# Fills, late loads and most of x issued inside the main part; twelve counts raised instead of all; modulation chain first in the setup

**Profile.** One profiled execution on the slowest core, in us unless ns is written; L12 is line 12 of the kernel. 1 busy time (PEld: TensorE's weight loads), 2 busy tenths in 40 slices (PEclk: granted clock), 3 DMA queues, 4 the chain that ended last, 5 costly groups with the idle time before them and its releaser, 6 DMA issues. The chain is left out here.

```text
span 1464.2 us, 17650 instructions
## 1 busy us (share of the span) xinstructions
PE 1110.0 (76%) x4972; PEld 550.3 (38%) x4973; DVE 1004.2 (69%) x1387; ACT 809.0 (55%) x1527; POOL 489.0 (33%) x290
## 2 busy tenths in 40 slices
PE   1246777889898888989888888989788575477852
PEld 0122343444444344444434444444333222255531
DVE  2048989889898888989898888989883430322222
ACT  0156665677786777777676767768643233122210
POOL 2025464334343433434343433434330070100026
PEclk8559977889898898989899998989796555599985
DMA  9400000000000000000000000000000010011113
GB/s 313 179 0 1 0 22 16 8 23 1 23 2 20 14 8 22 0 22 0 22 9 13 20 2 22 0 22 4 18 16 8 23 49 3 14 36 39 39 42 94
DMA packets 54642, 42.91 MB, mean 29 GB/s; under 512 B 8258, under 2 KB 48722, under 8 KB 54610
## 3 DMA queue, kind: packets, MB, share of 16 engines
q1 hardware_dynamic: 52562, 38.34, 9.0%
q0 software_dynamic: 2048, 4.20, 1.0%
HBM read 12.23 MB, written 17.30 MB: 20 GB/s over the span
## 5 line engine op out<-in xcount | busy, mean ns | idle before, releaser
L573 POOL TENSOR_TENSOR H<-H,c_s 128x1024 f32<-128x1024 f32 x128 | 317.8, 2499 | 398.3 <-DVE H L845 398.3
L1051 PE MATMUL bank<-H,ident 128*128 128x512 f32 x512 | 282.9, 685 | 12.8 <-POOL H L573 12.5
L845 DVE TENSOR_TENSOR_SCAN H<-dA,H 128x2048 f32<-128x2048 f32 x64 | 285.4, 4460 | 0.2
L642 ACT ACTIVATE dA<-dt_s,zero,a_neg 128x255 f32<-128x255 f32 x512 | 260.2, 588 | 12.6 <-DVE dt_s L974 12.1
L631 ACT ACTIVATE PT<-bank,zero 128x512 f32<-128x512 f32 x256 | 175.1, 684 | 122.5 <-PE bank L1083 120.6
L857 DVE TENSOR_REDUCE mx<-bank 128x2 f32<-128x512 f32 x256 | 175.2, 684 | 73.9 <-PE bank L1070 70.4
L838 DVE TENSOR_TENSOR H<-u_s,bank 128x512 f32<-128x512 f32 x256 | 160.8, 678 | 10.9 <-PE bank L1051 6.6
L1083 PE MATMUL bank<-stack 51*128 51x256 bf16 x512 | 111.1, 302 | 58.9 <-ACT PT L631 45.6
L1051 PEld LDWEIGHTS bank<-H,ident 128*128 128x128 f32 x512 | 105.8, 222 | 121.3 <-issue 99.5
L1070 PE MATMUL bank<-stack 48*128 48x256 bf16 x512 | 108.9, 296 | 35.3 <-DVE mx L857 35.0
L1036 PE MATMUL bank<-bc,pick 96*128 96x256 bf16 x512 | 101.0, 286 | 33.1 <-DVE H L838 26.8
(11 more groups left out here) (217 smaller groups left out, 1539.9 us busy)
## 6 DMA issues: line engine op xcount, KB each, us to landing
stack<-qk_p SPq DMA_DIRECT2D x384, 32.0 KB
sorted_x<-xf_all SPq DMA_DIRECT2D x10, 512.0 KB
sorted_y<-xf_all SPq DMA_DIRECT2D x10, 512.0 KB
dA<-sorted_x SPq DMA_DIRECT2D x40, 64.0 KB, 1.8
sorted_y<-dA SPq DMA_DIRECT2D x40, 64.0 KB, 1.6
x_all<-in_x SPq DMA_DIRECT2D x1, 2048.0 KB
w<-in_w SPq DMA_DIRECT2D x1, 2048.0 KB
out<-y_s SPq DMA_DIRECT2D x16, 128.0 KB, 1.7
```

The source lines that it names most:

```text
L573: tt(h, h, c.to_broadcast([P, NH, 2, T]), ALU.mult).then_inc(S["hc"], 1)
L642: last = nc.scalar.activation(dA[g % 2][:, j * U + n, 1:T], dt_u[:, j, 1:T], ACT.Exp, bias=zero[:], scale=a_neg[:, j, unit * U + n:unit * ...
L845: nc.vector.tensor_tensor_scan(flat, dA[g % 2][:].rearrange("p z t -> p (z t)"), flat, 0.0, ALU.mult, ALU.add).then_inc(S["scan"], 1)
L1051: last = mm(yb[:], ident[:], Hv[g % 2][:, :, n], start=g == 0 and n == 0, stop=g == NU - 1 and n == U - 1)
```

**Old kernel.**

| what | value |
|---|---|
| time, median of 3 runs (lowest to highest) | 1466.76 us (1462.26 to 1467.46) |
| the profiled execution's own time | 1466.13 us |
| its span | 1464.2 us |
| busy PE / DVE / ACT / POOL | 1110.0 / 1004.2 / 809.0 / 489.0 us |
| bytes moved by DMA | 42.91 MB |
| mean granted TensorE clock | 0.825 of full speed |

**Task.**

```python
mod = (_silu(c) @ wmod).reshape(16, 6, 1, 128)
sa, ca, ga, sb, cb, gb = (mod[:, 0], mod[:, 1], ..., mod[:, 5])
ga = (2 * (ga >= 0) - 1) * jnp.maximum(jnp.abs(ga), 0.25)      # gb the same
h = _layernorm(x) * (1 + ca) + sa
x = x + ga * ssm(h)          # in-projection, conv of 4 taps, scan over 256 steps, 16 states, out-projection
h = _layernorm(x) * (1 + cb) + sb
x = x + gb * ffn(h)          # 16-head attention, then 8 experts with top-1 routing
```

**Patch.** Counts that a setup event or the second half of the program needs above zero are the only ones raised (twelve, by TensorE at the head of its setup; `count` adds 2 for these alone). The zero fills, the loads of `w_proj`, the experts' weights and batches 4 to 15 of x move from the setup to the head of the main part's SyncE stream. Three loads (`cT`, `w_mod`, `a_log`) come first, with a semaphore of their own, and the modulation chain on ScalarE, VectorE and TensorE goes ahead of the diagonals and the tap products.

```diff
+    FIRST = 4
...
+        first_loads = [(cT[:], io["cT"]), (w_mod, io["w_mod"]), (a_log[:], io["a_log"])]
+        loads = [(w_conv[:], io["w_conv"]), (w_inT[:], io["w_inT"]), (x_all[:, 0:FIRST], io["x"][0:FIRST].rearrange("b d t -> d b t")),
...
+        late_loads = [(x_all[:, FIRST:], io["x"][FIRST:].rearrange("b d t -> d b t")), (w1[:], io["w1"].rearrange("e d h -> d e h")), (w2[:], io["w2"].rearrange("e (c p) d -> p e c d", p=P))]
...
+            event(name)
+            raised[name] = 2
+        raised["tokc"] = 2
+
+        def start_counts(eng):
+
+            for name, value in raised.items():
+                eng.sem_inc(S[name], value)
...
             def _(sp):
+                for tile, src in first_loads:
+                    sp.dma_start(tile, src).then_inc(s_first, 16)
                 for tile, src in loads:
                     sp.dma_start(tile, src).then_inc(s_load, 16)
-                sp.wait_ge(s_const, 1)
-                for tile, src in head_loads:
-                    sp.dma_start(tile, src).then_inc(s_late, 16)
-                for tile, src in late_loads:
-                    sp.dma_start(tile, src).then_inc(s_late, 16)
-
-                for table in (sorted_x, sorted_y):
-                    rows = table.rearrange("(p r) d -> p (r d)", p=P)
-                    for k in range(0, ROWS // P * D, len_zeros):
-                        sp.dma_start(rows[:, k:k + len_zeros], zeros).then_inc(s_late, 16)
                 sp.wait_ge(s_load, 16 * len(loads))
...
             def _(act):
...
-                act.wait_ge(s_load, 16 * len(loads))
+                act.wait_ge(s_first, 16 * len(first_loads))
                 act.wait_ge(s_const, CONSTS)
...
             def _(dve):
...
-                dve.wait_ge(s_load, 16 * len(loads))
+                dve.wait_ge(s_first, 16 * len(first_loads))
                 link(nc.vector.tensor_scalar(c_tmp[:, 0], cT[:], LEAST, None, ALU.max))
...
+                dve.wait_ge(s_load, 16 * len(loads))
+                dve.wait_ge(s_const, CONSTS)
                 for j in range(NH):
+                    for tap in range(TAPS):
+                        last = nc.vector.tensor_scalar(H[0][:, j * TAPS + tap, 0:P], ident[:], w_conv[:, j, tap:tap + 1], None, ALU.mult)
+                last.then_inc(s_diag, 1)
...
             def _(pe):
+                start_counts(pe)
                 pe.wait_ge(s_mod, 2)
...
+                pe.wait_ge(s_diag, 1)
+                for j in range(NH):
+                    last = nc.tensor.matmul(ring[j][:], mean_d[:], H[0][:, j * TAPS:(j + 1) * TAPS, 0:P], start=True, stop=True)
+                last.then_inc(s_tap, 1)
...
-                return times(eng, turn, per[name]) + (shift * per[name] + k + 2)
+                return times(eng, turn, per[name]) + (shift * per[name] + k + raised.get(name, 0))
...
         with nc.Block() as block:
             @block.sync
             def _(sp):
-                start_counts(sp)
-
-        with nc.Block() as block:
-            @block.sync
-            def _(sp):
+                sp.wait_ge(s_const, 1)
+                for tile, src in head_loads:
+                    sp.dma_start(tile, src).then_inc(s_late, 16)
+                for tile, src in late_loads:
+                    sp.dma_start(tile, src).then_inc(s_late, 16)
+
+                for table in (sorted_x, sorted_y):
+                    rows = table.rearrange("(p r) d -> p (r d)", p=P)
+                    for k in range(0, ROWS // P * D, len_zeros):
+                        sp.dma_start(rows[:, k:k + len_zeros], zeros).then_inc(s_late, 16)
+
                 def turn(k, d, p, prep, scan, query, maxi, weigh):
```

More of the change, by code:

```diff
@@ L68, in adaln_block @@
         S = {}
+        raised = {}
         def event(name, times=1):
@@ L192, in adaln_block @@
         s_load = ctx.enter_context(nc.semaphore("s_load"))
+        s_first = ctx.enter_context(nc.semaphore("s_first"))
         s_late = ctx.enter_context(nc.semaphore("s_late"))
@@ L199, in adaln_block @@
         s_tap = ctx.enter_context(nc.semaphore("s_tap"))
-        loads = [(x_all[:], io["x"].rearrange("b d t -> d b t")), (w_inT[:], io["w_inT"]), (w_conv[:], io["w_conv"]),
+        first_loads = [(cT[:], io["cT"]), (w_mod, io["w_mod"]), (a_log[:], io["a_log"])]
+        loads = [(w_conv[:], io["w_conv"]), (w_inT[:], io["w_inT"]), (x_all[:, 0:FIRST], io["x"][0:FIRST].rearrange("b d t -> d b t")),
                  (b_conv[:], io["b_conv"]), (w_dbl[:], io["w_dbl"]), (w_dtT[96:96 + R], io["w_dtT"]),
-                 (b_dt[:], io["b_dt"]), (a_log[:], io["a_log"]), (skip[:], io["skip"]), (rms_w[:], io["rms_w"]),
+                 (b_dt[:], io["b_dt"]), (skip[:], io["skip"]), (rms_w[:], io["rms_w"]),
                  (w_outT[:], io["w_outT"]), (ln[:], io["ln"]), (w_q[:], io["w_q"]), (w_k[:], io["w_k"]), (w_v[:], io["w_v"]),
-                 (gate_w[:], io["gate_w"]), (gate_b[:], io["gate_b"]), (cT[:], io["cT"]),
-                 (w_mod, io["w_mod"])]
+                 (gate_w[:], io["gate_w"]), (gate_b[:], io["gate_b"])]
         head_loads = []
@@ L212, in adaln_block @@
                 head_loads.append((w_proj[row:row + DK], io["w_proj"].rearrange("(g s j v) d -> s j v g d", s=2, j=QUAD, v=DK)[s, j]))
-        late_loads = [(w1[:], io["w1"].rearrange("e d h -> d e h")), (w2[:], io["w2"].rearrange("e (c p) d -> p e c d", p=P))]
+        late_loads = [(x_all[:, FIRST:], io["x"][FIRST:].rearrange("b d t -> d b t")), (w1[:], io["w1"].rearrange("e d h -> d e h")), (w2[:], io["w2"].rearrange("e (c p) d -> p e c d", p=P))]
         len_zeros = 4 * T
@@ L218, in adaln_block @@
         assert ROWS // P * D % len_zeros == 0
+        for tag in ("ln1", "rms", "ln2", "at", "mo"):
+            for step in ("cen", "sq", "var", "ln", "rs", "n"):
+                event(f"{tag}_{step}")
+        for name, times in (
+                ("h1", 1), ("xz_x", 1), ("conv", 1), ("xz_z", 1), ("z", 1), ("cut", 1), ("sig_a", 1),
+                ("sig_b", 1), ("sig", 1), ("silu", 1), ("dbl", 1), ("rank", 1), ("bc_read", 1), ("bc", 1), ("dtp", 1),
+                ("softp_m", 1), ("softp_a", 1), ("softp_b", 1), ("softp", 1), ("dt", 1), ("u", 1),
+                ("dec", 2 * NU), ("clamp", NU), ("Bb", 2 * NU), ("Bused", 2 * NU), ("Cb", 2 * NU), ("Cc", 2 * NU),
+                ("scan", NU), ("hc", 2 * NU), ("sum", 2 * NU),
+                ("yraw", 1), ("rms_add", 1), ("yout", 1), ("mix", 1), ("x1", 1), ("h2", 1), ("hn", 1), ("qk", 1), ("hi", 1),
+                ("r1", 1), ("mid", 1), ("lo", 1), ("v", 1), ("vc", 1),
+                ("smax", FILLS), ("mx", FILLS), ("mxT", 1), ("mxp", 1),
+                ("st", FILLS), ("pt", FILLS), ("pv", NHD // QUAD), ("vs", 1), ("den", 1), ("inv", 1), ("div", 1),
+                ("proj", 1), ("x2", 1), ("fin", 1), ("xf", 1), ("tok", 1), ("tokc", 1),
+                ("mod1", 1), ("mod2", 1), ("mod3", 1), ("bc_hi", 1), ("bc_mid", 1), ("bc_rest", 1), ("max_hi", 1),
+                ("max_rest", 1), ("max_mid", 1), ("inv_ln", 1)):
+            event(name, times)
+        for name in ("e_turned", "e_xt", "e_up", "e_gelu", "e_ht", "e_htc", "e_down", "e_y",
+                     "f_turned", "f_gate", "f_out"):
+            event(name)
[4 more added lines that the diff above has]
+                eng.sem_inc(S[name], value)
         with nc.Block() as block:
@@ L331, in _ @@
                     nc.vector.tensor_scalar(mods[:, m], mods[:, m], 1.0, None, ALU.add)
-                dve.wait_ge(s_tap, 1)
+                dve.wait_ge(s_load, 16 * len(loads))
+                dve.wait_ge(s_const, CONSTS)
                 for j in range(NH):
-                    nc.vector.scalar_tensor_tensor(w_tap[:, j], ring[j][:].rearrange("p (a c) -> p a c", c=P), float(D),
-                                                   w_inT[:, j * P:(j + 1) * P].rearrange("p (a c) -> p a c", a=1).to_broadcast([P, TAPS, P]),
-                                                   ALU.mult, ALU.mult)
+                    for tap in range(TAPS):
+                        last = nc.vector.tensor_scalar(H[0][:, j * TAPS + tap, 0:P], ident[:], w_conv[:, j, tap:tap + 1], None, ALU.mult)
+                last.then_inc(s_diag, 1)
                 for k, m in enumerate((2, 5)):
@@ L344, in _ @@
                     link(nc.vector.tensor_tensor(mods[:, m], c_tmp[:, 2], mods_abs[:, k], ALU.mult))
+                dve.wait_ge(s_tap, 1)
+                for j in range(NH):
+                    nc.vector.scalar_tensor_tensor(w_tap[:, j], ring[j][:].rearrange("p (a c) -> p a c", c=P), float(D),
+                                                   w_inT[:, j * P:(j + 1) * P].rearrange("p (a c) -> p a c", a=1).to_broadcast([P, TAPS, P]),
+                                                   ALU.mult, ALU.mult)
             @block.tensor
             def _(pe):
[L348 to L351, removed]
+                start_counts(pe)
                 pe.wait_ge(s_mod, 2)
@@ L356, in _ @@
                 last.then_inc(s_setup, 1)
```

(10 more changed lines are left out.)

**Forecast.** Nothing that computes bounds the stretch before the main part; SyncE's issue and count-raising block do. Opening at 21.5 instead of 56.8 us saves 35.3 us, against 0 to 5 us charged for moved traffic: 1432 us, range 1423 to 1442.

**After the run.** Change in run time: -2.3%.

The kernel after takes 1430.72 us (median of 4 runs, 1427.6 to 1433.04) against 1466.09 us (median of 4 runs) of the kernel before beside it: 35.4 us less, a ratio of 0.9765 with a 95% interval of 0.9743 to 0.9787.

The account below looks back on a forecast made before the run.

Parts of the forecast that it names:

- the setup's end was set by SyncE's queue and not by anything that computes: Ahead of the main part: SyncE issuing zero fills (20.44 and 12.81 us) holds the setup block open until 49.00 us.
- the 7.8 us ahead of the opening were the block that raises the counts: Between SyncE's last issue and the main part: SyncE's own block raising every count by two, with its end, 7.8 us.
- an opening at about 21.5 us would follow from a setup that ends at 20 to 21 us: Start of the main part: the setup's chain opens it at about 21.5 us instead of 56.8, saving 35.3 us.
- the loads were put at 12 to 14 us: Setup: loads land at about 12 to 14 us (14.19 before), set by issuing nineteen small loads, not x.
- the modulation chain was to go under loads and matmuls: Setup: the 3.6 us modulation chain between tap products and setup's end goes under the loads and matmuls.
- its terms: Setup's end: loads at 12 to 14 us, diagonals up to 16.11 us, four matmuls 3.78 us, tap products 1.28 us.
- the 3.6 us of modulation behind the tap products: Setup before the change: modulation chain between the tap products and the setup's end, put at 3.6 us.
- 0 to 5 us would be lost under the moved traffic: First turns of the main part: some 16 MB of moved traffic slows code fetches, charged 0 to 5 us.
- The rival: Unrolled first turns: traffic starves code fetches, shifts engine order in the loop, loses 45 us or more; slower 0.03.
- a TensorE clock that has idled less may give something back: First turns: a TensorE clock that has idled less may give back the 0 to 5 us charged for code fetches.

**Why the prediction was right in its total, and where its steps missed.**

The main cause: the main part could not open until SyncE had issued all fills and late loads and had then raised every count. Now it issues them behind the opening, and only twelve counts are raised, by TensorE and under the loads. The first matmul of the main part, its opening, moved from 56.83 to 22.09 us, 34.74 of the 35.4 us that the time fell by, and the stretch behind it stayed as long (1407.4 and 1406.6 us). Of the 34.74 us, 23.55 are the issue that went on behind the setup's own end (to 49.00 us, against 25.45 us on VectorE), 7.53 what lay between that and the opening (7.83 us, now 0.30), and 3.66 that the setup itself ends earlier (at 21.79 us). With the issue of fills and late loads alone put back into the setup the main part opened at 49.89 us and the kernel took 1461.15 us; with only the raising of all counts put back the main part opened at 29.38 us and the kernel took 1439.38 us.

- That the setup's end was set by SyncE's queue and not by anything that computes: right. With the issue of fills and late loads back in the setup, VectorE was done at 21.79 us, and the main part opened only 0.49 us after the last fill had been issued at 49.40 us, with fills still landing.
- That the 7.8 us ahead of the opening were the block that raises the counts: right. With that block back and no fill ahead of it the opening came 7.29 us later, and the trace has SyncE's 112 increments 63 ns apart, 7.0 us in all. Draining fills have no part in it.
- That an opening at about 21.5 us would follow from a setup that ends at 20 to 21 us: nearly, 22.09 and 21.79 us, but by luck, from two misses that cancel. First, the loads were put at 12 to 14 us, set by the issue of nineteen small loads and not by x. They had landed by 10.99 us in the kernel with the diagonals and their matmuls ahead of the modulation chain again, against 14.19 us before. Of these 3.2 us, half is that the last issue ended at 9.72 us instead of 11.34 us, and half that the last load landed sooner behind its issue (1.27 us instead of 2.85). `w_inT`, right behind the 2 MB of x before, took 2.15 us to issue and now takes 0.43 us, which points to the size of x for the first half; x, the order of the loads and the last load's size were not tried apart. Second, the modulation chain was to go under loads and matmuls. Only its last part did (the twelve small operations on `mods`, under the four matmuls). Its first part went ahead of the diagonals, waited for GpSimd's constants at 10.04 us, and held the diagonals from 10.99 to 14.90 us. With the diagonals first again that setup ended at 21.77 us and the kernel took 1431.98 us: the new order brings nothing, and the gain in the setup, 25.45 to 21.8 us, is for the most part that of the earlier loads. The sum itself was loose, too: its terms make 19 to 21 us and not 20 to 21, and the 3.6 us of modulation behind the tap products are 2.4 us, from 23.07 to 25.45 us; 3.6 counts the tap products in.
- That 0 to 5 us would be lost under the moved traffic, to slower code fetches: nothing was. The stretch from the opening to the first scan was cut in two: two groups of matmuls (two of the layer norm's variance, sixteen of the input projection) and the rest. The rest took 34.91 us before, without any DMA traffic, and 34.89 us after, at a DMA share of 0.97, and the two groups were in no kernel slower than before (7.79 us together). With twenty more fills of 512 KB behind the others, DMA engines busy until about 90 us, the rest took 34.89 us again and the kernel 1430.49 us. The rival, that the traffic starves code fetches and costs 45 us or more, did not show in any row. The Trainium skill, in "SBUF — State Buffer", section "SBUF: two separate sides", says that engines and DMA reach SBUF through separate ports and cannot slow each other. By that rule, the trace agrees: 34.91 us at a DMA share of 0.00, 34.89 us at 0.97.
- That a TensorE clock that has idled less may give something back: something came back, but not by the idle time. From opening to first scan it is 42.70 us before and 41.57 us after, and the 1.1 us lie in those two groups of matmuls, 1.22 and 6.57 us before, 0.71 and 5.97 us after. With the issue of fills and late loads back in the setup, where TensorE had idled for 29.51 us, they took 1.22 and 5.37 us; with the diagonals first again, where it had idled for 4.75 us, 1.22 and 6.51 us; with twenty more fills, where it had idled for 1.71 us, about as in after, 1.22 and 5.31 us. Each kernel was traced once, and what sets these durations stays open.

**What to carry to other kernels.**

A block ends with its slowest queue, so look at what the DMA-issuing engine is doing when all that compute are idle: issue time counts there, even where nobody needs the data for another hundred us. Move such transfers behind the opening, to where the first turns load nothing; and count semaphore increments as instructions that run one after another (63 ns apart on SyncE here), or give them to an engine that waits anyway: the twelve on TensorE, 1.7 us from the first to the last, lie under the loads. Before reordering a short chain, read which of its inputs comes last: in this setup the order changed nothing, while loads that landed 3.2 us earlier brought its end forward.

**What the runs showed of the hardware.**

VectorE's clamp of `c_tmp`, 128x16, took 0.17 us before, and 2.70 us in the kernel after, where it starts while GpSimd fills `stack`. From the timeline of after:

```profile
3.73 1.79 POOL L290 MEMSET stack<- 128x2048 bf16 x1
...
4.60 2.70 DVE L341 TENSOR_SCALAR c_tmp<-cT 128x16 f32<-128x16 f32 x1 [4.60 <-DMA a_log<-in_a_log]
...
5.47 1.79 POOL L291 MEMSET stack<- 128x2048 bf16 x1
...
7.40 0.17 DVE L344 MEMSET vA<- 128x128 f32 x1
```

It ends at 7.30 us, with GpSimd's second fill (5.47 + 1.79 = 7.26 us); the memset behind it takes 0.17 us. In the four experiments it started at 4.70 to 4.81 us, took 2.49 to 2.60 us, and so ended at 7.30 us each time, whenever it had started. It cost nothing, since ScalarE waits for GpSimd's constants until 10.04 us anyway. The Trainium skill, in "SBUF — State Buffer", section "Who interferes with whom", says that a `tensor_scalar` can need the port pair that VectorE shares with GpSimd, and that whoever issues first has the pair for its whole instruction while the other is fully blocked. By that rule, the trace agrees that VectorE was blocked; but it was blocked beyond the fill under way, which ended at 5.52 us, over the whole of the next one.

The first centring matmuls of the main part took 0.67 us at a granted clock of 1.00 (2.4 GHz) where TensorE had been idle for 1.70 us, and 1.19 to 1.20 us at 0.50 (1.2 GHz) where it had been idle for 4.75 us (diagonals first again), 29.51 us (fills and late loads issued in the setup again) or 35.61 us (before). With all counts raised in a block of their own again they took 1.19 us after 8.99 us idle, though the window around them shows 1.00. The modulation's twelve matmuls, too, took 2.74 us in after, behind 11.59 us idle, and 1.53 us before, right behind four others, with 1.00 in both windows. There duration and granted clock disagree, which stays open.
